# Spreading the low weight parts, the fill's order and the final sums of an attention and mixture-of-experts kernel

**Trace summary.** One profiled execution on the slowest core, in us unless ns is written; L12 is line 12 of the kernel. 1 busy time (PEld: TensorE's weight loads), 2 busy tenths in 40 slices (PEclk: granted clock), 3 DMA queues, 4 the chain that ended last, 5 costly groups with the idle time before them and its releaser, 6 DMA issues.

```text
span 706.2 us, 16787 instructions
## 1 busy us (share of the span) xinstructions
PE 660.5 (94%) x4658; PEld 620.0 (88%) x4659; DVE 530.5 (75%) x1072; ACT 391.6 (55%) x1245; POOL 426.9 (60%) x495
## 2 busy tenths in 40 slices
PE   7977999999999999947999999999999999999976
PEld 7875998889898888847898999999999999999966
DVE  4876887888888987768999666666666666666796
ACT  5965778777777677655643444444444444444432
POOL 5724545754488777653564077767777777775281
PEclk9998999999999999968999999999999999999999
DMA  8201363255447886529422144444444444455694
GB/s 240 48 9 30 105 211 98 87 170 164 124 119 158 164 137 137 132 67 195 74 64 76 40 68 73 75 75 74 68 74 71 71 73 74 74 104 91 177 412 172
DMA packets 77044, 79.03 MB, mean 112 GB/s; under 512 B 21738, under 2 KB 70228, under 8 KB 76980
## 3 DMA queue, kind: packets, MB, share of 16 engines
q1 hardware_dynamic: 56932, 53.66, 29.4%
q0 software_dynamic: 15760, 18.96, 16.0%
q10 hardware_dynamic: 4288, 5.64, 2.3%
HBM read 47.22 MB, written 31.01 MB: 111 GB/s over the span
## 4 chain that ended last, share of the span: by engine, by line
PE 57%; DMA 11%; SPq 9%; issue 7%; DVE 6%; ACT 6%; POOL 3%; ACTq 0%; DVEq 0%; POOLq 0%
PE ps L1299 46%; DMA slots_scratch<-record,slot 7%; SPq L568 5%; SPq L569 4%; PE ps L1364 3%; PE ps L1508 3%; ACT prob L833 2%; DMA xin<-in_x 2%; PE ps L1500 2%; PE ps L1345 1%; POOL slots_scratch L708 1%; PE ps L1330 1%; DVE hmax L1078 1%; DMA xrow<-xn_scratch,slots 1%; PE ps L1403 1%
## 5 line engine op out<-in xcount | busy, mean ns | idle before, releaser
L765 POOL DMA_INDIRECT acc_scratch<-yrow,slots x71 | 113.0, 1591 | 76.5 <-ACT yrow L953 56.4
L953 ACT ACTIVATE yrow<-ps,slots 128x256 f32<-128x256 f32 x71 | 33.7, 475 | 147.7 <-PE ps L1299 147.7
L1299 PE MATMUL ps<-AU,pTh 128*128 128x256 f32 x512 | 101.3, 290 | 0.0
L1299 PE MATMUL ps<-AU,xTh 128*128 128x512 f32 x256 | 96.2, 420 | 4.6 <-DVE xTl L1093 4.6
L1225 DVE TENSOR_TENSOR uv<-ps,b 128x704 f32<-128x704 f32 x71 | 63.3, 892 | 47.2 <-PE ps L1299 47.2
L1299 PE MATMUL ps<-w13h,uxTh 128*128 x284 | 97.7, 344 | 0.0
L1299 PE MATMUL ps<-w13h,uxTl 128*128 x284 | 91.6, 322 | 0.0
L1299 PE MATMUL ps<-w13l,uxTh 128*128 x284 | 91.3, 322 | 0.0
L708 POOL DMA_INDIRECT slots_scratch<-record,slot x64 | 65.7, 1026 | 39.0 <-DMA slots_scratch<-record,slot 26.8
L758 POOL DMA_INDIRECT xrow<-xn_scratch,slots x71 | 70.5, 993 | 26.7 <-issue 20.1
L1299 PEld LDWEIGHTS ps<-AU,pTh 128*128 128x128 f32 x512 | 82.3, 191 | 0.0
(11 more groups left out here) (239 smaller groups left out, 1966.3 us busy)
## 6 DMA issues: line engine op xcount, KB each, us to landing
sums<-acc_scratch SPq DMA_DIRECT2D x16, 512.0 KB, 10.4
w_raw<-in_L_ffn_w SPq DMA_DIRECT2D x16, 352.0 KB, 4.5
xin<-in_x SPq DMA_DIRECT2D x32, 128.0 KB, 2.9
xres<-in_x SPq DMA_DIRECT2D x32, 128.0 KB, 3.1
acc_scratch<-x SPq DMA_DIRECT2D x32, 128.0 KB, 2.5
xn_scratch<-xn SPq DMA_DIRECT2D x32, 128.0 KB, 2.5
xn2T_scratch<-xn2T SPq DMA_DIRECT2D x32, 128.0 KB
xrow<-xn2T_scratch SPq DMA_DIRECT2D x32, 128.0 KB, 3.7
```

Source lines behind the costliest of these rows:

```text
L765: pool.indirect_dma_start(acc_dram[u % 2], bass.IndirectOffsetOnAxis(ap=slots[:, u, 0:1], axis=0), yrow[:, m % YRING, :], None, compute_op ...
L953: act.activation(yrow[:, y, :], ps[:, 6 + m % 2, 0:D], ACT.Copy, scale=slots[:, bass.ds(u, 1), 1].bitcast(F32)).then_inc(y_ok, 1)
L1299: last = pe.matmul(out, stationary(k, a), moving(k, b), start=(k == 0 and i == 0 and not begun), stop=(k == n - 1 and i == len(PARTS) - 1) ...
```

**Starting point.**

| quantity | value |
|---|---|
| time, median of 3 | 707.52 us (706.68 to 707.58) |
| profiled execution, its own time | 707.94 us |
| span of its profile | 706.2 us |
| TensorE (PE) matmul busy | 660.5 us, 94% |
| VectorE (DVE) busy | 530.5 us, 75% |
| ScalarE (ACT) busy | 391.6 us, 55% |
| GpSimd (POOL) busy | 426.9 us, 60% |
| PE idle before the score matmuls, ended by VectorE's xTl (whole span) | 4.6 us |
| share of the chain that ended last: PE, DMA, SyncE's queue | 57%, 11%, 9% |

**Reference program.**

```python
x = x + _L0_xattn_ref(_layernorm(x), ctx_768, Wq, Wk, Wv, Wo, bo)
x = x + _L0_ffn_ref(_layernorm(x), gate_w, gate_b, w1, b1, w3, b3, w2, b2, sw1, ..., sb2)
# in the second: softmax router, top 2 of 8 by scores + gate_b, then
h = silu((x @ w1 + b1) * (x @ w3 + b3)); oe = h @ w2 + b2     # per expert, hidden width 352
return sum_e(rw * oe) + shared_expert(x)
```

**Patch.**

- Steps 3 and 4 of attention are now in the fill order: PE transposes the new tile before the scores of the one before it, and VectorE makes its low part before the maxima. ScalarE's first softmax work is moved ahead, between the last copies of the preparation.
- The high parts w13h of five experts are made by ScalarE in steps 28 to 34 instead of 33 to 37. Of the ten low chunks that belong to them, four are made on GpSimd in steps 29 to 32 and six on VectorE in steps 33 and 34. Before, VectorE made six of them in steps 35 to 37, and the rest among the units. The other six stay on VectorE among the units, at steps 15 to 19.
- VectorE's tables of the routed units are spread between three units instead of one, and the low parts w2l start two units later.
- The final sums of the accumulators run in another order (the tiles of the last shared units first), and each GpSimd addition of 128x1024 is cut into four of 128x256.

The diff, without context lines and small adaptions:

```diff
@@ -384,7 +384,7 @@
-        FILL = 3
+        FILL = 5
@@ -436,8 +436,13 @@
-        act_steps = {("U", 2, 0): 0, ("U", 4, 1): 1, ("U", 7, 1): 2}
+        row_steps = {("U", 2, 0): 0, ("U", 4, 0): 1, ("U", 7, 0): 2}
+        exp_steps = {("U", 4, 1): (0, 0), ("U", 5, 0): (0, 1), ("U", 7, 1): (1, 0)}
+        high_at = {28: (0,), 29: (1,), 30: (2,), 31: (3,), 32: (4, 5), 33: (6, 7), 34: (8, 9)}
+        low_at = {33: (4, 5), 34: (6, 7, 8, 9)}
+        pool_low_at = {29: 0, 30: 1, 31: 2, 32: 3}
@@ -452,6 +457,13 @@
+        early_quads = [NA // QUAD, NT // QUAD - 1] + list(range(NA // QUAD + 1, NT // QUAD - 1))
+        sum_order = early_quads + [q for q in range(NT // QUAD) if q not in early_quads]
+        def summed(q):
+            return sum_order.index(q) + 1
@@ -582,14 +594,14 @@
-            for q in range(NT // QUAD):
+            for q in sum_order:
-                    sp.wait_ge(both_ok, q + 1)
+                    sp.wait_ge(both_ok, summed(q))
@@ -714,6 +726,10 @@
+                if s in pool_low_at:
+                    e, k = divmod(pool_low_at[s], KD)
+                    pool.wait_ge(w13_hi, KD * e + k + 1)
+                    pool.tensor_tensor(w13l[:, e, k, :], w13_raw[:, e, k, :], f32(w13h[:, e, k, :]), ALU.subtract).then_inc(w_lo, 1)
@@ -774,10 +790,12 @@
-            for q in range(NT // QUAD):
-                both = [sums[:, i, q, :, :].rearrange("p a d -> p (a d)") for i in range(2)]
+            for q in sum_order:
-                pool.tensor_tensor(both[0], both[0], both[1], ALU.add).then_inc(both_ok, 1)
+                for i in range(QUAD):
+                    row, other = (sums[:, n, q, i, :] for n in range(2))
+                    last = pool.tensor_tensor(row, row, other, ALU.add)
+                last.then_inc(both_ok, 1)
@@ -854,9 +879,16 @@
-                if (kind, j, i) in act_steps:
-                    s = act_steps[kind, j, i]
-                    tile_step(s, s % 2)
+                if (kind, j, i) in row_steps:
+                    s = row_steps[kind, j, i]
+                    if s > 0:
+                        normed(s + 1)
+                    high_row(s)
+                if (kind, j, i) in exp_steps:
+                    t, half = exp_steps[kind, j, i]
+                    exp_heads(t, *((HS, HS + 4) if half == 0 else (HS + 4, HEADS)))
+                    if half == 1:
+                        exp_rest(t)
@@ -888,6 +920,9 @@
+            high_row(3)
+            exp_heads(1, HS + 4, HEADS)
+            exp_rest(1)
@@ -898,8 +933,8 @@
-                if 33 <= s < 33 + EARLY13:
-                    high13(s - 33)
+                for n in high_at.get(s, ()):
+                    high13(n // KD, n % KD)
@@ -983,8 +1017,9 @@
-                if isinstance(s, int) and 5 <= s < 5 + E - EARLY13:
-                    high13(s - 5 + EARLY13)
+                if isinstance(s, int) and 8 <= s < 8 + E - EARLY13:
+                    high13(s - 8 + EARLY13, 0)
+                    high13(s - 8 + EARLY13, 1)
@@ -1092,7 +1127,7 @@
-                for part in (low_rows, maxima) if s == 0 else (maxima, low_rows):
+                for part in (low_rows, maxima) if s < FILL else (maxima, low_rows):
@@ -1174,20 +1209,19 @@
-                if s >= 35:
-                    low13(s - 35)
-            def low13(e):
-                for k in range(KD):
-                    wait(dve, w13_hi, KD * e + k + 1)
-                    last = dve.tensor_tensor(w13l[:, e, k, :], w13_raw[:, e, k, :], f32(w13h[:, e, k, :]), ALU.subtract)
-                last.then_inc(w_lo, 1)
+                for n in low_at.get(s, ()):
+                    low13(n // KD, n % KD)
+            def low13(e, k):
+                wait(dve, w13_hi, KD * e + k + 1)
+                dve.tensor_tensor(w13l[:, e, k, :], w13_raw[:, e, k, :], f32(w13h[:, e, k, :]), ALU.subtract).then_inc(w_lo, 1)
+            unit_low_at = {15: (10,), 16: (11,), 17: (12,), 18: (13,), 19: (14, 15)}
@@ -1226,15 +1260,16 @@
-                if isinstance(s, int) and 5 <= s < 5 + E:
-                    low2(s - 5)
-                if isinstance(s, int) and 5 + E <= s < 5 + E + E - 3:
-                    low13(s - 5 - E + 3)
+                if isinstance(s, int) and 7 <= s < 7 + E:
+                    low2(s - 7)
+                if isinstance(s, int) and s in unit_low_at:
+                    for n in unit_low_at[s]:
+                        low13(n // KD, n % KD)
-                    dve.wait_ge(both_ok, q + 1)
+                    dve.wait_ge(both_ok, summed(q))
@@ -1269,12 +1304,14 @@
+            unit_step(4, 4)
-            unit_step(4, 4)
+            unit_step(5, 5)
+            unit_step(6, 6)
```

More of the change, by code:

```diff
@@ L795, in high_row, with exp_heads, exp_rest @@
                 act.activation(xTh[:, t % 2, :], ps[:, 0, 0:D], ACT.Copy).then_inc(xTh_ok, 1)
+            def exp_heads(t, first, end):
+                p = t % 2
+                wait(act, nmax_ok, t + 1)
+                wait(act, inv_ok, t - 1)
+                wait(act, PT_ok, 2 * t - 2)
+                for h in range(first, end):
+                    act.activation(prob[:, p, h * NK:(h + 1) * NK], ps[:, s_bank(p) + h // 8, h % 8 * NK:(h % 8 + 1) * NK],
+                                   ACT.Exp, bias=nmax[:, p, h - HS:h - HS + 1], scale=SCALE,
+                                   accum_out=hsum[:, p, h:h + 1])
+            def exp_rest(t):
+                p = t % 2
+                wait(act, sub_ok, t + 1)
+                act.activation(prob[:, p, 0:HS * NK], prob[:, p, 0:HS * NK], ACT.Exp, scale=SCALE).then_inc(exp_ok, 1)
             def tile_step(s, par):
@@ L816, in tile_step @@
                 t = s
-                if has(t, NT):
+                if has(t, NT) and t != 3:
                     high_row(t)
@@ L827, in tile_step @@
                 if has(t, NT):
[L828 to L837, removed]
+                    exp_heads(t, HS, HEADS)
+                    exp_rest(t)
             def load_wq(g):
@@ L914, in begin_step, with high13 @@
                     zero_rows((acc_dram[0], xn2_dram, acc_dram[1])[s - 8][T:T + PADS, :].unsqueeze(1))
-            def high13(e):
+            def high13(e, k):
                 act.wait_ge(raw13_in[e], 32)
@@ L921, in high13 @@
                     act.wait_ge(eid_ok, 1)
-                for k in range(KD):
-                    act.activation(w13h[:, e, k, :], w13_raw[:, e, k, :], ACT.Copy).then_inc(w13_hi, 1)
+                act.activation(w13h[:, e, k, :], w13_raw[:, e, k, :], ACT.Copy).then_inc(w13_hi, 1)
             def high2(e):
@@ L1197, in unit_step @@
                     row = sums[:, 0, NT // QUAD - 1, t - RD, :]
-                    dve.wait_ge(both_ok, NT // QUAD)
+                    dve.wait_ge(both_ok, summed(NT // QUAD - 1))
                     dve.wait_ge(Y_ok, t + 1)
@@ L1285, in _ @@
                                      in1=step_experts[:, 4:4 + NU], op0=ALU.mult, op1=ALU.add).then_inc(eid_ok, 1)
-            unit_steps(dve, unit_step, begun=5)
+            unit_steps(dve, unit_step, begun=7)
         @block.tensor
@@ L1470, in unit_step @@
                         pe.wait_ge(eid_ok, 1)
-                        pe.wait_ge(w_lo, 2 * E)
+                        pe.wait_ge(w_lo, (1 + KD) * E)
                     both = pe.value_load(step_experts[0:1, bass.ds(s - R0, 1)], min_val=0, max_val=E * E - 1)
```

**Outcome.** The kernel now needs 0.82% less time.

The changed kernel took 702.04 us (median of 5, 699.22 to 704.61) against 707.58 us before (median of 5, 706.68 to 709.78): a ratio of 0.9918, 95% interval 0.9891 to 0.9945. It is faster in all three, by 0.4 to 0.8%. Its executions lie further apart than those of before, and its first profile is of the fastest of the five (699.22 us, span 697.4), so a profile of a slower one is shown as well.

A forecast was written before the change was run, and what follows sets the result against it. TensorE was taken to bound the kernel, so only its waits could pay: fill -2.5, passage -4.5, attention +3.1, tail -2.5 sum to -6.4 us, giving 701.1 us. In 8 of 10 cases between 695.5 and 706.5.

The forecast's parts named there:

- its largest term: Passage from attention to the units: low chunks taken away and tables spread, -4.5 us.
- The fill: Start of attention: TensorE waits 4.6 us for xTl; transposes and low rows ahead give half back, -2.5 us.
- The tail: Last shared tiles: GpSimd additions of a quarter of the length, needed sums first, give back about 2.5 us.
- Attention's price: Attention steps: four with GpSimd chunks and ScalarE copies cost 2.8 us; six VectorE chunks in steps 33 and 34, +0.3 us.
- The passage: From attention to the units: 1.7 us for one chunk pair, about 1 for another, some 2 for tables; taken as -4.5 us.
- a bound of some 4 us: Before the first routed unit: records' scatter ends at 375.3 us, then slot load and gather of 4.77 us; unit some 4 us after.
- The first two terms: In the passage: 1.7 us from the chunk pair ahead of the first unit's xTl, about 1 us from the pair delaying logits.
- the strongest way to a slower end: GpSimd chunks delay each attention step and the records' scatter by 1.5 us; first routed unit waits, about 709 us; slower: 0.10.
- The sum: Whole kernel: fill -2.5, passage -4.5, attention +3.1, tail -2.5 make -6.4 us, giving 701.1 us.

The follow-up runs named there:

- all three: The changed kernel's three measurements against the kernel before: ratios 0.9918, 0.9963 and 0.9945.
- the two later measurements: The changed kernel, unaltered, measured twice more against the kernel before: 708.25 against 710.43 us (0.9963) and 707.69 against 711.34 us (0.9945).

**Why the prediction was right in its time and wrong in a step.**

The main cause of the measured gain is the fill order and the final sums. A kernel with these two alone took 703.7 us where the kernel before took 711.3 and the whole change 707.7, all in the same rounds. The low parts and the spread tables, which the prediction gave its largest term, gave none of it: alone they made the kernel slower, 714.4 against 708.9 us.

**The fill.** The prediction gave 2.5 us for transposes and low rows ahead of the scores. VectorE's maxima of the scores mark the steps: from the first tile's to the ninth's it took 61.6 to 63.0 us in seven profiles with the new order and 63.9 to 65.3 in four without. TensorE's 4.6 us of waiting for xTl before the scores is gone, and its waiting for it ahead of the next transposes rose from 0.8 to 2.9 us. The size fits, but the time doesn't prove it: alone, the part measured 707.2 against 708.9 us, which the spread of the runs doesn't separate from nothing. In the profile of that kernel one step of attention with a late input tile (11.3 us instead of 8.4) took most of the gain back, and that tile came late in kernels without the new order too.

**The tail.** The prediction gave 2.5 us, and the sums alone measured 2.6 us (706.3 against 708.9). The mechanism was the one stated: the low rows xTl, which VectorE makes from two inputs in SBUF, were held up by GpSimd's long additions. Before, the three that started inside an addition took 2.5 to 2.6 us and the others 0.42 to 0.43, 1222 ns in the mean; with quarters of the additions it was 539 ns. From the last routed unit's transposes to VectorE's last addition 4.3 us were gained (55.5 us instead of 59.8). What the prediction didn't see is that the pieces cost GpSimd 27.3 us instead of 19.5, and that the output transfers go out in order behind the last of them: from VectorE's last addition to the end it now takes 2.2 us more. VectorE's own two last additions of 128x1024 now run beside GpSimd's and take 1.75 us each instead of 1.22.

**Attention's price.** The prediction charged 2.8 us for the GpSimd chunks and ScalarE copies, 0.7 us a step by steps 11 to 13. The three steps from tile 28's maxima to tile 31's took 23.8 to 24.2 us in six profiles with the chunks and 23.0 in five without, so 0.3 us a step. The price was over-stated, a size of a term.

**The passage: the step that failed.** The prediction took 4.5 us from the passage from attention to the routed units: 1.7 us for a pair of chunks ahead of the first unit's xTl, 1 us for the logits and 2 us for the tables, within a bound of some 4 us that the scattered records (the routed tokens' entries, which GpSimd writes to DRAM and which must have landed before the first routed rows can be gathered) leave ahead of the first routed unit. The first two terms don't show: TensorE's wait for that xTl fell from 3.6 to 2.1 us, but from tile 31's maxima to it the kernels with the chunks moved took 28.0 to 31.3 us and the others 29.4 to 31.0. The work behind it did shorten: from the first unit's xTl to the first routed transposes, 69.2 to 70.2 us with TensorE's wait for the gather taken off, instead of 73.2 to 73.7. VectorE makes four of these low chunks in that stretch in the first profile, and made ten before.

The bound was read as a fixed time, and too small. In the one trace that it was read from, the first gather was issued 12.6 us before its use, and 3.1 us would have done, so some 9.5 us were spare. But that margin is not fixed either. The records took 57.0 us in the profile of before and 58.6, 63.0, 66.0 and 67.0 us in the four profiles of kernels with the low parts and three records in flight; TensorE then waited 0, 2.9, 5.4 and 7.4 us for the first gather. In the last profile of the whole change the wait of 5.4 us takes back more than the 4.2 us of shorter work, and the transposes of the second routed unit followed the first by 5.7 us, where it was 4.4 without a wait and 3.5 in the kernel before.

That the records do this is shown by one changed line: with four of them in flight instead of three, the kernel with the low parts alone went from 0.7% slower than before (714.4 against 708.9 us) to 0.4% faster (708.0 against 710.4). The whole change with four took 701.2 us against 708.9, while the kernel without the low parts gained nothing from the fourth record (705.3 against 703.7). So the low parts can give some 0.4% once the chain is out of the way, and in the kernel as changed the records' chain keeps it. This wait was in the prediction as the strongest way to a slower end, with its cause put into attention steps 1.5 us longer; it came with steps 0.3 us longer.

**The sum.** 701.1 us were forecast and 702.0 measured, and that is in part luck, because errors cancelled: attention cost about 1 us where nearly 3 was charged, and the passage gave its 4.5 us in one profile of the whole change and lost them to the gather's wait, in part or in full, in the other two. In the two later measurements the gain was 2.2 and 3.7 us, and there the sum itself was too hopeful.

**Still open.** Whether the low parts also make the records' chain longer isn't settled: with them it took 58.6 to 67.0 us in four profiles, without them 57.0 to 61.5 in four, and the two ranges overlap; with four in flight it took 55.4 and 57.3 with them and 55.3 without. Whether they add anything to the fill order and the sums with four in flight isn't shown either: 701.2 against 708.9 us and 705.3 against 711.3 us are from different rounds, and their intervals overlap. The fill order and the sums together won 7.7 us, more than the 1.8 and 2.6 us of each alone; the intervals are wide enough for that.

**What to carry to other kernels.**

When work is taken out of a stretch, look for the chain beside it that must end by the same point, and how far ahead it ends; in the kernel with the low parts alone, one more transfer in flight turned a loss of 0.7% into a gain of 0.4%. A margin of a few microseconds against a chain of dependent DMAs, read from one profile, is a sample: take it from several executions before counting on it. Where two engines get in each other's way over a long operation, cutting that operation helps the waiting engine, but count what the pieces cost and who waits for the last of them.

**What the runs showed of the hardware.**

A scattered record's time to land fell by half along one chain. In the kernel with the fill order and the sums alone, these are the times from issue to landing for the records of 312 to 340, 340 to 360 and 360 to 386 us:

```profile
DMA to landing us min/median/max: 3.1/6.7/10.5
...
DMA to landing us min/median/max: 2.4/5.5/6.5
...
DMA to landing us min/median/max: 2.4/3.3/4.8
```

The expert biases (16 transfers of 176 KB) are loaded beside the first of these, and shared tiles beside the first two. The Trainium skill, page "DMA: Bandwidth & Descriptors", section "Latency and other measured facts", gives the access latency of the device's memory as 0.2 us on average and 2 us at high load. The trace agrees in direction, but the median of a whole scatter was 3.4 us longer beside the loads, more than the 1.8 us between those two figures. That the loads are the cause was not tried.

VectorE's subtraction of two inputs in SBUF (xTl) fell from 1222 to 539 ns in the mean with shorter GpSimd additions beside it, while hTl, which has one input in PSUM, stayed at 553 and 550 ns. The Trainium skill, page "SBUF — State Buffer", section "Who interferes with whom", says that a VectorE instruction with two SBUF inputs contends with a GpSimd instruction that reads SBUF, and that the contention is over an exclusive lock. The trace agrees: before, xTl took 2.5 to 2.6 us when it started inside a GpSimd addition of 2.45 us, and 0.42 to 0.43 us otherwise. Cutting has a price: a quarter of GpSimd's addition took 0.74 us in the median, where a quarter of the 2.45 us of the long one is 0.61 us.
